# Splitting the query and key weights on ScalarE and VectorE, two heads' share at a time, instead of on GpSimd

## The edit

GpSimd's loop is removed. ScalarE copies a chunk to its high part, and VectorE then subtracts it from the raw weights. Chunks 0 and 1 are split at the end of expert tiles 66 and 68, chunk 2 after head 1, chunks 3 to 7 after heads 3, 5, 7, 9 and 11 of group 0, ahead of what else VectorE has there. TensorE waits in each head of group 0 for that head's chunk instead of for all eight.

```diff
+QK_TILES = (66, 68)
...
@@ TensorE, project
                 pe.wait_ge(freed, H)
+                if H < NH:
+                    pe.wait_ge(qk_lo, h // 2 + 1)
...
-            pe.wait_ge(qk_lo, QK_CHUNKS)
             head(0, 0, prev=False, prev2=False)
...
@@ ScalarE
+            def split_qk(c):
+
+                act.wait_ge(*scattered(RB))
+                act.wait_ge(s_rawqk, 16 * QK_CHUNKS)
+                cs = slice(c * QK_CHUNK, (c + 1) * QK_CHUNK)
+                copy(wall[0][:, cs], plain[1][:, cs]).then_inc(qk_hi, 1)
...
+                    if f == 0 and i in QK_TILES:
+                        split_qk(QK_TILES.index(i))
...
                     if a == 0 and h % 2 == 0 and h // 2 + 1 < VO_CHUNKS:
                         split_vo(h // 2 + 1)
+                    if a == 0 and h % 2 == 1 and (h + 3) // 2 < QK_CHUNKS:
+                        split_qk((h + 3) // 2)
...
             head(1, 1)
+            split_qk(2)
...
@@ VectorE
+            def split_qk(c):
+
+                dve.wait_ge(qk_hi, c + 1)
+                cs = slice(c * QK_CHUNK, (c + 1) * QK_CHUNK)
+                v.tensor_tensor(wall[1][:, cs], plain[1][:, cs], f32(wall[0][:, cs]), ALU.subtract).then_inc(qk_lo, 1)
...
+                    if f == 0 and i in QK_TILES:
+                        split_qk(QK_TILES.index(i))
...
                         split(E, VO_AT, VO_CHUNK, [(h // 2 + 1, h // 2 + 1)])
+                    if a == 0 and h % 2 == 1 and (h + 3) // 2 < QK_CHUNKS:
+                        split_qk((h + 3) // 2)
...
             head(1, 0, prev2=False)
+            split_qk(2)
...
@@ GpSimd
-            pool.wait_ge(*scattered(RB))
-            pool.wait_ge(s_rawqk, 16 * QK_CHUNKS)
-            for c in range(QK_CHUNKS):
-                cs = slice(c * QK_CHUNK, (c + 1) * QK_CHUNK)
-                p.tensor_copy(wall[0][:, cs], plain[1][:, cs]).then_inc(qk_hi, 1)
-                pool.wait_ge(qk_hi, c + 1)
-                p.tensor_tensor(wall[1][:, cs], plain[1][:, cs], f32(wall[0][:, cs]), ALU.subtract).then_inc(qk_lo, 1)
             pool.wait_ge(rows_step, 5)
             stored(pool, 0, ENOUGH_FIRST)
```

## The program it belongs to

```python
x = x + 0.5 * ffn(layernorm(x), gate_up_proj, down_proj, router_w)   # 8 experts, top 2 of them per row
x = x + attn(layernorm(x), W_K, W_Q, W_V, W_O)                       # 16 heads of 128, causal
x = x + 0.5 * ffn(layernorm(x), gate_up_proj, down_proj, router_w)
# x: (16, 256, 256) float32; W_Q, W_K, W_V: (16, 128, 256); W_O: (256, 2048)
# gate_up_proj: (8, 352, 256); down_proj: (8, 256, 176)
```

## The kernel as it stood

| | |
|---|---|
| median time | 1694.25 us |
| the profiled execution | 1690.45 us, its span 1688.4 us |
| TensorE busy | 1553.6 us (92%) |
| VectorE busy | 1034.9 us (61%) |
| ScalarE busy | 774.8 us (46%) |
| GpSimd busy | 555.8 us (33%) |
| mean granted TensorE clock | 0.985 |
| GpSimd's split, first operation to last start | 126.8 to 152.1 us |
| first matmul of head 0 | 249.96 us |

### Profiler output for the unedited kernel

The page is one execution under the profiler, slowest core; times in us unless marked ns, Lnnn a source line. Parts: engine busy times, 40 slices in busy tenths (PEclk is TensorE's granted clock), DMA queues, the critical chain, the costliest instruction groups (busy, mean ns, idle before and its releaser), DMA issues.

```text
span 1688.4 us, 32433 instructions
## 1 busy us (share of the span) xinstructions
PE 1553.6 (92%) x10304; PEld 1421.9 (84%) x10304; DVE 1034.9 (61%) x3520; ACT 774.8 (46%) x2213; POOL 555.8 (33%) x828
## 2 busy tenths in 40 slices
PE   5499999999999999999999999999999999889991
PEld 5489988888889888888988888888889898778991
DVE  6766765665655656555655655565555556668884
ACT  1345554554444444444444444444444455445551
POOL 2766102322333332332333233223323322301265
PEclk9999999999999999999999999999999999989996
DMA  6394441000000000000000000000000011125475
GB/s 243 110 306 129 144 141 70 14 1 1 13 14 20 7 26 1 26 13 13 14 14 19 8 20 18 16 4 23 14 14 14 28 46 30 59 85 162 149 241 162
DMA packets 71564, 102.65 MB, mean 61 GB/s; under 512 B 9324, under 2 KB 59116, under 8 KB 71404
## 3 DMA queue, kind: packets, MB, share of 16 engines
q1 hardware_dynamic: 39532, 48.14, 9.1%
q0 software_dynamic: 12288, 33.57, 6.2%
q10 hardware_dynamic: 19584, 18.88, 3.2%
HBM read 58.48 MB, written 42.07 MB: 60 GB/s over the span
## 4 chain that ended last, share of the span: by engine, by line
PE 72%; DVE 13%; POOL 5%; issue 4%; ACT 4%; DMA 1%; DVEq 0%; SPq 0%; POOLq 0%; ACTq 0%
PE bank L446 16%; PE bank L448 15%; PE bank L447 15%; PE bank L607 6%; PE bank L614 5%; PE bank L625 5%; PE bank L606 3%; PE bank L626 2%; POOL hi_plain L1419 2%; POOL area L1432 2%; ACT area L833 2%; PE bank L492 2%; PE bank L522 2%; PE bank L469 1%; PE bank L459 1%
## 5 line engine op out<-in xcount | busy, mean ns | idle before, releaser
L1432 POOL TENSOR_TENSOR area<-area,rsum 128x128 f32<-128x128 f32 (+1 forms) x512 | 248.4, 505 | 812.5 <-DVE rsum L1259 812.4
L723 ACT ACTIVATE area<-bank 128x512 f32<-128x512 f32 (+1 forms) x528 | 282.3, 538 | 405.5 <-PE bank L448 207.8
L833 ACT ACTIVATE area<-area,nmax 128x128 f32<-128x128 f32 (+1 forms) x512 | 228.3, 447 | 304.8 <-DVE nmax L1253 304.5
L446 PE MATMUL bank<-wall_hi,xhi 128*128 128x256 f32 (+2 forms) x1088 | 355.3, 327 | 6.0 <-DVE xlo L1139 5.5
L1265 DVE COPY area<-bank 128x384 f32<-128x384 f32 x256 | 142.5, 557 | 321.8 <-PE bank L614 321.5
L448 PE MATMUL bank<-wall_hi,xlo 128*128 128x256 f32 (+2 forms) x1088 | 319.8, 294 | 0.0
L447 PE MATMUL bank<-wall_lo,xhi 128*128 128x256 f32 (+2 forms) x1088 | 319.3, 293 | 0.0
L1253 DVE CUSTOM_DVE_ANT_0 area<-bank,causal 128x128 f32<-128x128 f32 (+1 forms) x512 | 163.1, 355 | 123.3 <-PE bank L607 120.0
L446 PE MATMUL bank<-xhi,wall_hi 128*128 128x512 f32 x512 | 212.9, 416 | 7.8 <-DVE xlo L1236 7.8
L446 PEld LDWEIGHTS bank<-wall_hi,xhi 128*128 128x128 f32 (+1 forms) x1088 | 206.8, 190 | 15.0 <-issue 13.1
L447 PEld LDWEIGHTS bank<-wall_lo,xhi 128*128 128x128 f32 (+1 forms) x1088 | 208.3, 191 | 0.2
(11 more groups left out here) (164 smaller groups left out, 2835.6 us busy)
## 6 DMA issues: line engine op xcount, KB each, us to landing
y_rows<-area ACTq DMA_DIRECT2D x72, 256.0 KB, 2.9
lo_plain<-ffn_w_dram SPq DMA_DIRECT2D x16, 608.0 KB, 6.8
area<-x_slots SPq DMA_DIRECT2D x72, 128.0 KB
lo_plain<-x_slots SPq DMA_DIRECT2D x72, 128.0 KB
resid<-x_dram SPq DMA_DIRECT2D x8, 512.0 KB, 7.0
lo_plain<-qk_w_dram SPq DMA_DIRECT2D x8, 512.0 KB, 6.3
out_dram<-resid SPq DMA_DIRECT2D x8, 512.0 KB, 3.3
lo_plain<-vo_w_dram SPq DMA_DIRECT2D x7, 512.0 KB, 7.0
```

What stands on the lines that cost most here:

```text
L446: mm(out_, a_hi, b_hi, start=start, stop=False, **kw)
L723: copy = lambda o, i: nc.scalar.activation(o, i, ACT.Copy)
L833: nc.scalar.activation(prob[b][:, cs], prob[b][:, cs], ACT.Exp, bias=nmax[:, b, i:i + 1], scale=-1.0, accum_out=psum_e[:, b, i:i + 1]).the ...
L1432: p.tensor_tensor(prob[b][:, cs], prob[b][:, cs], rsum[:, b, i:i + 1].to_broadcast([P, w]), ALU.mult).then_inc(norm_done, 1)
```

## Expected

TensorE's queue, busy 92% of the span, was taken as the bound. Losses of 2.6 us (heads 5, 7), 1.5 (head 3), 0.7 (head 11) and 1.6 (tiles) sum to 6.4 us, giving 1700 us, between 1695 and 1704.5.

## Measured

Slower: a run takes 0.51% more time than it did.

The changed kernel takes 1702.59 us, the median of six runs (1702.2 to 1704.99), against 1693.47 us for six runs of the kernel before (1692.65 to 1697.7). The ratio is 1.0051, with a 95% interval of 1.0038 to 1.0064: about 9 us slower.

A forecast was written before the change was run, and what follows sets the result against it.

The forecast's parts named there:

- Taking the split off GpSimd: Middle of the expert loop: removing about 27 us of GpSimd subtractions, which nothing waited for, was claimed to be worth nothing.
- Shares where VectorE has nothing else to do: Heads of group 0 where a share stands alone on VectorE: its 1.5 us was claimed to be hidden.
- Heads 5 and 7: Group 0: VectorE's adds leave 0.16 us idle before its next copy, so each share costs about 1.3 us, together 2.6 us.
- Head 11: Group 0, where VectorE also has a layer norm: the added share was claimed to cost perhaps 0.7 us.
- The two tiles: Expert tiles 66 and 68: each should lose about 0.8 us, judged from a similar VectorE statistics block; 1.6 us together.
- Head 3: Group 0: row numbers come after the share, GpSimd's gather waits for them, normalisation queues behind four gathers; 1.5 us more.

## Looking back

### Why the prediction was right, and where its terms were off

The forecast was 1700 us, slower, and 1702.59 us was measured. The main cause is the one forecast: each share (the split of two heads' weights) stops VectorE's queue for 1.5 us or more (a wait for ScalarE, then 1.23 us), and TensorE pays wherever that queue already has other work before it serves TensorE. The trace loses 2.3 us from tile 66 to head 1, of which 2.0 us by tile 70, and 6.0 us in heads 3, 5, 7 and 11 of the first attention group. The parts show it: with only the two expert tiles changed the kernel took 1.9 us more than before (ratio 1.0012, 1.0001 to 1.0023), with only the heads changed 7.4 us more (1.0047, 1.0033 to 1.0061). Together that is 9.3 us, where the whole change adds 9.1 us.

- Taking the split off GpSimd is worth nothing: right. Expert tiles took 2.11 us each from 126 to 154 us with GpSimd splitting beside them, and 2.11 us without. GpSimd worked 26.6 us less in all, and TensorE had waited for none of it.
- Shares where VectorE has nothing else to do are free: right for heads 1 and 9, whose steps were unchanged (8.56 us into head 2, 8.91 us into head 10).
- Heads 5 and 7 cost 2.6 us together: 2.3 us measured. Head 11 costs 0.7 us: 0.6 us measured.
- The two tiles cost 1.6 us: 2.0 us measured. The term was sized by a similar block of VectorE work, but here VectorE also waited 0.91 us for ScalarE's copy, where 0.26 us had been read for attention.
- Head 3 costs 1.5 us: 3.1 us measured, the term that was most off. The gather did start 1.48 us later. But TensorE's idle stretch there grew from 2.53 to 3.84 us, and the granted clock behind it was 0.64 from 296 to 300 us, where it was 1.00 before: the matmuls that followed ran slowly, which is the other 1.6 us. The prediction left the clock out of its sum. With the share behind the row numbers the step at head 3 was 11.99 us, where the change has 14.76 us and the kernel before 11.66 us.

The sum of the measured terms from tile 66 to head 15 is 8.3 us where 6.4 us were forecast, and it accounts for the measured difference of 9.1 us within its uncertainty (0.38% to 0.64% are 6.4 to 10.8 us). Behind the first group the two profiled executions move apart by another 3.4 us, mostly in clock falls of about 1.4 us each, which differ from trace to trace with no change of code there. Whether the longer wait of head 3 caused the fall there is not settled. The clock fell in both traces with a wait of 3.8 us, and also in one of four with waits of 2.5 to 2.9 us; and at the same place of the next six groups, where TensorE waited 2.55 to 2.70 us in all six traces, it fell in 16 of 36 cases. So a fall needs no longer wait, and part of the 3.1 us of head 3 may be chance.

That it is the place and not the amount of work is shown by two runs with the same shares in the same group. With the shares behind VectorE's other duties that group lost 2.2 us instead of 6.0 us (by its trace; its median, 1700.23 us, can't be told from the 1702.59 us of the change): the gather of head 3 was on time and the clock did not fall behind it, and heads 5, 7 and 11 lost 0.34 us less each, as the wait for ScalarE was gone. With the shares in the middle of the next heads, where VectorE had 1.78 us to spare, four heads lost 0.8 to 1.0 us each, for another reason that the prediction had not thought of: GpSimd's normalisation of the probabilities, which TensorE waits for, took 1.87 us beside a share and 0.97 us elsewhere.

### What to carry to other kernels

Work on an idle engine far ahead of its use was worth nothing to remove here. Before moving such work to a queue that feeds TensorE, look at what stands next in that queue at each new place: a share of 1.2 us was free in two heads and cost 3.1 us in a third, ahead of the row numbers for a gather (1.5 us for the late gather, 1.6 us with the clock). Put such work behind the duties that others wait for, and count the wait for its own input (0.26 us in one place, 0.91 us in another). Then check which GpSimd work runs beside it, and allow for what the clock may take after a wait of TensorE, mostly 1.3 to 1.6 us where it fell here.

### What the runs showed of the hardware

VectorE's subtraction of two tiles in SBUF nearly doubled a pair of GpSimd multiplies beside it, 1.87 us for 0.97 us. All of it is in the multiply that started under the share: it took 1.30 us, in all four heads where this happened, for a usual 0.40 us, and ended 0.26 us after the share; the second took its usual 0.60 us. The Trainium skill, "SBUF — State Buffer", section "SBUF: two separate sides", says that a VectorE operation with two SBUF inputs and a GpSimd operation that reads SBUF lock each other out of a shared pair of ports for a whole instruction. The trace agrees: the pair of multiplies became 0.90 us longer under a share that ran for 1.05 us after they started. In the expert loop no such effect was seen: there VectorE's operations beside GpSimd's split read one operand from PSUM, and the low part of a tile's rows took 0.42 us with the split beside it and without.

TensorE's clock fell at one gather and not at the same gather of another run, with the same wait. Group 2, before and then changed, timeline of TensorE:

```profile
595.94 0.55 PE L614 MATMUL bank<-ident,area 128*128 128x128 f32 x3 [2.60 <-POOL area L1432]
```

```profile
604.68 0.90 PE L617 MATMUL bank<-ident,area 128*128 128x128 f32 x3 [2.58 <-POOL area L1457]
```

A wait of 2.6 us was followed by transposes at full clock in the one (0.55 us) and at the lower level in the other (0.90 us), and the head's step was 11.73 us in the one and 13.12 us in the other. What decides it these runs do not tell. The repeats of one kernel go with the clock: of twenty runs of the kernel before, the six with a mean granted clock of 0.980 or 0.981 took 1695.73 to 1700.48 us, the fourteen with 0.983 or 0.984 took 1691.94 to 1696.99 us.
